# Graph attention on one core: spreading the node numbers of a supertile on ScalarE, in two operations, in place of one on VectorE

### What is the reference?

```python
h = jnp.maximum(_layernorm(x, axis=-1), 0.0)
q = (h @ Wq).reshape(N, 4, 8); k = (h @ Wk).reshape(N, 4, 8); v = (h @ Wv).reshape(N, 4, 8)
scores = jnp.einsum('ehd,ehd->eh', q[dst], k[src]) * inv_sqrt_d
m = jax.ops.segment_max(scores, dst, num_segments=N)
m = jnp.where(jnp.isfinite(m), m, jnp.zeros_like(m))
e = jnp.exp(scores - m[dst])
denom = jax.ops.segment_sum(e, dst, num_segments=N)
msg = jax.ops.segment_sum(e[:, :, None] * v[src], dst, num_segments=N)
attn_out = msg / jnp.maximum(denom, 1e-16)[:, :, None]
x = x + (h + attn_out.reshape(N, 32) @ Wo)
```

### What was edited?

`at_expand` leaves VectorE, where it compared `dst_row` with the partition's node number in one operation. On ScalarE it squares the difference in place, and then takes relu(1 - square), which is 1 for equal numbers and 0 for others. The second operation waits for the first by a new semaphore, `apart`. In ScalarE's turn it stands between the one-hot and the scale factors.

```diff
@@ VectorE
-            def at_expand(itg, it, u):
-                g = number(itg, u, UA)
-                dve.wait_ge(at["window_loaded"][u % C], (chunk(itg, u, UA) + 1) * 32)
-                dve.wait_ge(at["query_ready"], g + 7)
-                V.tensor_scalar(spread[:, u % C, :], dst_row[:, u % C, :], nodes[:, bass.ds(it * UA + u, 1)], None,
-                                ALU.is_equal).then_inc(at["expanded"], 1)
...
                     if u % C == 1 and seventh:
                         at_message(*seventh)
-                    if now:
-                        at_expand(*now)
                     if ninth:
                         at_merge_sums(*ninth, sums_at[u])
@@ ScalarE
+            def at_expand(itg, it, u):
+
+                g = number(itg, u, UA)
+                act.wait_ge(at["window_loaded"][u % C], (chunk(itg, u, UA) + 1) * 32)
+                A.activation(dst_row[:, u % C, :], dst_row[:, u % C, :], ACT.Square, scale=-1.0,
+                             bias=nodes[:, bass.ds(it * UA + u, 1)]).then_inc(at["apart"], 1)
+                act.wait_ge(at["apart"], g + 1)
+                act.wait_ge(at["query_ready"], g + 7)
+                A.activation(spread[:, u % C, :], dst_row[:, u % C, :], ACT.Relu, bias=one[:, 0:1],
+                             scale=-1.0).then_inc(at["expanded"], 1)
...
                     if eighth:
                         at_absent(*eighth)
                     if sixth:
                         make_onehot(at, *sixth, UA, UA - C, WA, at_onehot[:, sixth[2] % C, :, :])
+                    if now:
+                        at_expand(*now)
                     if eighth:
                         at_scales(*eighth)
```

More of the change, by code:

```diff
@@ L307, in build @@
         tp |= {"sh_loaded": ring("tp_sh_loaded", U)}
-        at = sems("at", "expanded", "query_ready", "score_step", "turned", "scanned", "backed", "diffed",
+        at = sems("at", "expanded", "apart", "query_ready", "score_step", "turned", "scanned", "backed", "diffed",
                   "probed", "msg_ready", "absent_ready", "merge_step", "merge_relu", "merge_exp", "merged",
@@ L808, in at_turn @@
                 for u in range(UA):
-                    now, second, fifth, sixth, seventh, eighth, ninth = (
-                        back(here, before, u, k, UA) for k in (0, 2, 5, 6, 7, 8, 9))
+                    second, fifth, sixth, seventh, eighth, ninth = (
+                        back(here, before, u, k, UA) for k in (2, 5, 6, 7, 8, 9))
                     if second:
@@ L1338, in at_turn @@
                 for u in range(UA):
-                    sixth, eighth = (back(here, before, u, k, UA) for k in (6, 8))
+                    now, sixth, eighth = (back(here, before, u, k, UA) for k in (0, 6, 8))
                     if eighth:
```

### What did one profiled run look like?

The page is one execution under the profiler, slowest core; times in us unless marked ns, Lnnn a source line. Parts: engine busy times, 40 slices in busy tenths (PEclk is TensorE's granted clock), DMA queues, the critical chain, the costliest instruction groups (busy, mean ns, idle before and its releaser), DMA issues.

```text
span 12069.8 us, 219141 instructions
## 1 busy us (share of the span) xinstructions
PE 8325.7 (69%) x36905; PEld 6307.0 (52%) x36905; DVE 4499.5 (37%) x13369; ACT 5939.7 (49%) x20416; POOL 8896.8 (74%) x9404
## 2 busy tenths in 40 slices
PE   5666666666666666666588888875555557888888
PEld 3333333333333333333388888864444446888888
DVE  2111112111111211111222222257676767777777
ACT  3333333333333333333344444456666666777777
POOL 6777776777777777777677777767777775777776
PEclk9999999999999999999999999975555555555555
DMA  2222222333333222222211111134444443555554
GB/s 62 53 53 52 53 53 55 54 53 53 54 54 54 55 53 53 53 53 53 46 17 17 17 17 17 17 86 114 113 113 113 114 112 87 120 120 121 120 120 110
DMA packets 1586482, 825.23 MB, mean 68 GB/s; under 512 B 1038414, under 2 KB 1490258, under 8 KB 1586305
## 3 DMA queue, kind: packets, MB, share of 16 engines
q1 hardware_dynamic: 1285761, 593.61, 19.6%
q0 software_dynamic: 300672, 231.08, 12.5%
HBM read 598.15 MB, written 225.35 MB: 68 GB/s over the span
## 4 chain that ended last, share of the span: by engine, by line
POOL 49%; issue 27%; DMA 7%; PE 7%; DVE 4%; ACT 4%; POOLq 1%; DVEq 1%; ACTq 1%; SPq 0%
POOL rows L1151 40%; POOL arena L1151 9%; DMA arena<-tab_kv,idx 3%; PE psum L1455 2%; DMA rows<-tab_cv,idx 2%; ACT dist L1222 2%; PE psum L1475 2%; PE psum L1446 1%; ACT onehot L1227 1%; DMA rows<-tab,idx 1%; ACT psum L1403 1%; DMA rows<-tab_tp,idx 1%; POOLq L1158 1%; DVE arena L919 0%; PE psum L1657 0%
## 5 line engine op out<-in xcount | busy, mean ns | idle before, releaser
L1151 POOL DMA_INDIRECT rows<-tab,idx x4698 | 4437.6, 945 | 1492.9 <-issue 1422.5
L1475 PE MATMUL psum<-onehot,rows 128*33 128x64 f32 x9396 | 1323.7, 312 | 2263.2 <-ACT onehot L1227 1145.9
L1222 ACT ACTIVATE dist<-iota,rel 128x64 f32<-128x64 f32 (+1 forms) x9396 | 2651.8, 345 | 254.0 <-DVE off L497 99.0
L1475 PEld LDWEIGHTS psum<-onehot,rows 128*33 128x33 f32 x9396 | 959.8, 167 | 3397.0 <-issue 3205.1
L537 DVE TENSOR_TENSOR acc<-acc,psum 33x64 f32 (+1 forms) x2610 | 544.7, 209 | 5004.4 <-PE psum L1475 4916.2
L1151 POOL DMA_INDIRECT rows<-tab_cv,idx x1566 | 1479.3, 945 | 575.5 <-issue 528.6
L1243 ACT ACTIVATE arena<-psum,b 64x384 f32<-64x384 f32 x522 | 300.1, 575 | 3228.0 <-PE psum L1446 3221.6
L1151 POOL DMA_INDIRECT arena<-tab_kv,idx x1566 | 1496.5, 956 | 529.8 <-issue 492.0
L1151 POOL DMA_INDIRECT rows<-tab_tp,idx x1566 | 1479.1, 945 | 529.7 <-issue 453.5
L1227 ACT ACTIVATE onehot<-dist,one 128x192 f32<-128x192 f32 (+1 forms) x3132 | 1506.8, 481 | 316.5
L1657 PE MATMUL psum<-onehot,arena 128*128 128x64 f32 x6264 | 1472.1, 425 | 217.1 <-DVE arena L925 214.7
(11 more groups left out here) (215 smaller groups left out, 7692.0 us busy)
## 6 DMA issues: line engine op xcount, KB each, us to landing
tab_w<-arena SPq DMA_DIRECT2D x522, 384.0 KB
arena<-tab_w SPq DMA_DIRECT2D x522, 384.0 KB
arena<-tab_dst SPq DMA_DIRECT2D x522, 192.0 KB
rows<-tab,idx POOLq DMA_INDIRECT x4698
arena<-in_feat SPq DMA_DIRECT2D x522, 48.0 KB
rows<-tab_tp,idx POOLq DMA_INDIRECT x1566, 2.4
arena<-tab_kv,idx POOLq DMA_INDIRECT x1566
rows<-tab_cv,idx POOLq DMA_INDIRECT x1566
```

The costliest lines, as they stand in the source:

```text
L1151: pool.indirect_dma_start(into[0:n_rows, u, j, 0:width], None, source[:, :], bass.IndirectOffsetOnAxis(ap=idx[0:n_rows, u, j:j + 1], axis= ...
L1222: ins = A.activation(dist[:, j * width:(j + 1) * width], iota[:, 0:width], ACT.Square, bias=rel[:, bass.ds(it * ring + u, 1), j])
L1475: ins = M.matmul(psum[0:D + 1, u % 2, 0:W], rows[:, u, j, 0:D + 1], onehot[:, u, j, :], start=(j == 0), stop=(j == T - 1))
```

### How fast was the old version?

| | before |
|---|---|
| time, median of 3 runs | 12072.45 us (12069.43 to 12072.9) |
| the profiled execution | 12071.82 us, span 12069.8 us |
| PE, DVE, ACT, POOL busy over the span | 69%, 37%, 49%, 74% |
| busy in 8200 to 9800 us, attention alone: PE, DVE, ACT, POOL | 901.75, 1119.86, 989.98, 1212.02 us of 1600 |
| the chain that ended last | POOL 49%, issue 27%, DMA 7%, PE 7% |

### Did it help?

Run time stayed within half a per cent, up by 0.23%.

| | before | after |
|---|---|---|
| time, median of 13 runs each | 12070.26 us (12068.25 to 12072.9) | 12097.64 us (12092.18 to 12103.19) |
| ratio to before | 1 | 1.0023, 95% interval 1.0015 to 1.003 |
| the profiled execution's span | 12069.8 us | 12101.2 us |
| GpSimd's 1566 gathers in attention, first start to last end | 1973.4 us | 2003.1 us |
| of that: time in gathers | 1496.5 us | 1525.0 us |

The kernel is 27.4 us slower, 0.23%. The first rows are from the kernel after: busy time in the same stretch as the earlier trace rows, the groups of ScalarE and GpSimd in 8400 to 9400, as in the earlier trace rows, and the instances of the new first operation over the run.

What follows compares the result with a forecast made beforehand. It took GpSimd's gathers (3.77 us per supertile) as the pace, with ScalarE's new turn (3.65 to 3.8 us) level. Adding 0.03 us per supertile, 15 us, to the time before gave 12088 us, range 12058 to 12190 us.

Steps and rivals of the forecast that it cites:

- 15 us for waits on ScalarE: In attention, waits ScalarE still has that can't all be hidden: about 0.03 us added per supertile, 15 us.
- a time within 0.2% of before: Whole kernel: the outcome of a time nearly unchanged, given chance 0.50.
- one over 0.2% slower: Whole kernel: the outcome of a clear slowdown, given chance 0.43.
- GpSimd sets the pace: In attention, GpSimd's gathers limit the speed: 1.256 us each, 3.77 us for the three of a supertile.
- the size of ScalarE's turn: ScalarE's work per supertile in attention: 2.45 to 2.5 us before, 3.65 to 3.8 us with the two new operations.
- a 615 ns row for each: Each new ScalarE operation was sized by the 128x384 one-hot Relu; two and one gap make 1.25 to 1.3 us.
- the 0.06 us of overlap: In ScalarE's turn, some 0.06 us taken off the new work because it overlaps with the next operation.
- share the pace: In attention, ScalarE at 3.65 to 3.8 us per supertile stands level with GpSimd at 3.77, so both limit it.
- the rings of nine supertiles: In attention, rings of nine supertiles absorb jitter between engines, though not all of ScalarE's remaining waits can be hidden.
- VectorE was not on the path, so this gains nearly nothing: In attention, VectorE waits for gathers, so taking 465 ns per supertile off it gains nearly nothing.
- waits for the message product: GpSimd's few waits in attention for VectorE's message product, 19.8 us in 1000, would at most shrink.

Runs made afterwards that it cites:

- the first dummy run: Kernel after, with a useless 128x384 comparison on VectorE where the spreading stood, ScalarE's two operations kept: 12096.69 us, 3.9 us above before on its chip.

### Why the number was right and the reason wrong

**The main cause of the slowdown is a collision between VectorE's second scan and GpSimd's gathers.** The change took 27.4 us (12070.26 to 12097.64 us, ratio 1.0023). VectorE runs two scans for running maxima one behind the other, once in three supertiles; the first hands its maxima to the second. In the kernel before and in the kernel after this second scan reads both its inputs from SBUF. A gather that started more than 0.035 us and less than some 0.2 us behind the second scan's start took 1.5 to 1.66 us in place of 0.944. The kernel before had 2 gathers of over 1.3 us in the steady part of attention (8060 to 9960 us), the kernel after 63. With the change left as it is and one of the scan's two SBUF inputs moved to PSUM, gathers that start at the same point of the scan took 0.944 us, and the kernel was 13.3 us faster than the kernel before on the same chip, not 27.4 slower.

**That the time fell inside the forecast's range was luck.** The forecast of 12088 us was the time before and 15 us for waits on ScalarE; those waits were not there, and a loss of another kind, not in its sum, took 27.4 us. It also gave the better chance (0.50) to a time within 0.2% of before, and 0.43 to one over 0.2% slower; measured was 0.23%.

**Right: GpSimd sets the pace.** A supertile costs three gathers, 1.25 us from start to start. Over attention the idle time between gathers was 477.0 us before and 478.1 after.

**Right: the size of ScalarE's turn; wrong: what it does.** The forecast put the turn, full with the two new operations, at 3.65 to 3.8 us, from a 615 ns row for each (its own terms, with the 0.06 us of overlap taken off, add up to 3.64 to 3.74). They measured 599 and 615 ns, and the turn, 1000 us less 40.3 of idle time over 261.5 supertiles, 3.67 us, against 3.77 us before and 3.83 after for GpSimd's three gathers. So ScalarE was left 0.15 us a supertile in which it waited for VectorE, and did not share the pace. The forecast then added 15 us for waits that ScalarE could no longer hide. Next to nothing of them was seen: GpSimd's idle time between gathers grew by 1.1 us, and with a useless operation of the old length put back on VectorE and ScalarE busy 1419 of 1600 us, the kernel stood 3.9 us above before, not 27.4. That fits the forecast's remark that the rings of nine supertiles absorb jitter, which was not tested.

**Wrong: "VectorE was not on the path, so this gains nearly nothing".** This is the step that failed. It asked what a shorter VectorE turn could gain and left out what it could move; that the gathers themselves would get longer was a term put at nothing. (Their waits for the message product, which were to shrink, grew from 19.8 to 26.2 us in 1000.) The products at the head of VectorE's turn wait for a gather to land, so the whole turn has a fixed distance to the next gathers. Taking out an operation of 465 ns moved the second scan some 0.45 us earlier: it used to start 0.4 to 0.6 us behind one gather's start and 0.7 to 0.9 us ahead of the next one's, and now starts together with the first of the two. Before, 141 of 168 scans had a gather starting 0.7 to 0.9 us behind their start; after, 142 of 166 had one starting between 0.1 us ahead and 0.2 us behind.

**The sum, in gathers.** The time that gathers took beyond 0.944 us, in the steady part of attention, comes within 3.1 us of every difference in time, but for the kernel with the spreading moved to the end of VectorE's turn (5.7 us off), whose attention runs on to 10111 us, past the end of the window. In the table this time is the stretch; the dummy is a useless operation on VectorE where the spreading stood, and the hand-over is the buffer between the two scans:

| kernel | stretch less that of before, us | time less that of before on the same chip, us |
|---|---|---|
| after | +29.3 | +27.4 |
| after, dummy of the old length on VectorE | +4.5 | +3.9 |
| after, dummy of a third | -1.3 | -4.4 |
| after, hand-over of the scans in PSUM | -12.7 | -13.3 |
| before, hand-over in PSUM | -5.4 | -7.4 |
| before, spreading at the end of VectorE's turn | +100.1 | +105.8 |
| the same, hand-over in PSUM | +26.3 | +28.9 |

The stretch of before, 13.9 us, was taken on the first chip. Counted beyond the plain gather of its own trace (0.946 or 0.947 us on the other chips), the second row would be +1.4, the third -4.4, the fifth -7.3 and the last two +97.1 and +23.7.

The change by itself is two terms of opposite sign. Inside the second scan the stretch went from 6.7 to 41.8 us, a loss of 35.1; and 6.2 us inside the old spreading operation on VectorE are gone. The second term can be seen in the runs with the hand-over in PSUM: 13.3 us under before with the spreading on ScalarE, 7.4 with it on VectorE. So without the collision the move to ScalarE would be worth some 6 us, on the fast side; the two runs were on different chips and the intervals of their ratios overlap, so that this is likely and not shown.

**By which rule.** The Trainium skill (SBUF — State Buffer, Who interferes with whom, and SBUF: two separate sides) says that VectorE and GpSimd share one port pair as an exclusive lock, which the one that starts first holds and the other waits for, and that a VectorE operation with two SBUF inputs contends there with a GpSimd operation that reads SBUF. The trace agrees on the operands: the scan with both inputs in SBUF stretches gathers to 1.66 us, the same scan with one in PSUM leaves them at 0.944. It agrees on the order too: where the gather started from some 0.04 us ahead of the scan to 0.033 us behind its start, it was the scan that took longer, up to 1.014 us in place of 0.935. That a gather counts as such an operation is what these runs add, for the same section of the Trainium skill reports that `tensor_tensor`, also with two inputs, was not seen to stall a DMA. It differs on the end as well: the Trainium skill gives about 115 ns behind the end of VectorE's operation for the DMA that it measured, and here the gather ended some 0.75 us behind it, as if it had nearly all of its work still to do. The two numbers time different DMAs.

**What stays open.** In the last kernel of the table gathers are kept out until the end of a spreading operation that only follows the scan, though the scan reads just one SBUF operand; the kernel stood 28.9 us above before. Why was not settled. The old spreading operation keeps gathers waiting by itself too, though its second input is a single column: in the kernel before, the 90 gathers that started some 0.09 to 0.27 us into it took up to 1.138 us and ended 0.81 to 0.83 us behind its end, 6.1 us in all. No run was made to find the reason.

### What carries over to other kernels?

When the engine that sets the pace is GpSimd issuing gathers, compare the mean duration of its instructions, not only its waits: its idle time was the same to 1 us, and the loss was in 63 instructions of the 1566. Before an operation is moved off VectorE, ask which operations behind it have both inputs in SBUF and where they will then stand against the next gather; better, give one of the inputs a place in PSUM, which here took 7.4 us off the kernel before and some 40 us off the kernel after (from 27.4 above before to 13.3 below, on two chips). An engine that is busy 88% of a stretch is not for that reason the limit.

### What did the runs show of the hardware that was not expected?

- A gather is kept waiting only if it starts inside the scan, more than some 0.035 us behind its start. The 57 gathers that started up to 0.1 us ahead of it and the 26 that started up to 0.033 us behind took 0.944 us; the scans took up to 1.014 us in place of 0.935 instead. A gather that starts 0.8 us into the scan (it takes 0.935 us) is not late either: 103 took 0.943 us.
- A kept gather ends about 0.75 us behind the scan's end, wherever inside the scan it started (1.566 us at 0.1 to 0.2 us, 1.239 us at 0.4 to 0.5 us).
- A shorter operation can wait on its side: the old spreading operation, 0.414 us in the median, took 0.61 us in the mean when it started 0.4 to 0.5 us behind a gather's start.
- The same kernel took 12070.26, 12086.5 and 12092.75 us on three chips, while the changes measured here were of 4 to 106 us. Most of it is in the gathers: in the five passes without attention they took 2.8 to 4.0 us a pass more in the dummy's trace from the third chip than in that of the kernel before from the first, with a plain gather of 0.947 us against 0.944. Without the kernel before on the same chip the first dummy run, 12096.69 us, would have read as no better than the kernel after, 12097.64 us.
